# Sorted expert tiles with the weights as the stationary operand and the turned row as the moving one

**Profile.** The page is one execution under the profiler, slowest core; times in us unless marked ns, Lnnn a source line. Parts: engine busy times, 40 slices in busy tenths (PEclk is TensorE's granted clock), DMA queues, the critical chain, the costliest instruction groups (busy, mean ns, idle before and its releaser), DMA issues.

```text
span 658.0 us, 16853 instructions
## 1 busy us (share of the span) xinstructions
PE 582.7 (89%) x5165; PEld 380.6 (58%) x5165; DVE 437.7 (67%) x1829; ACT 395.5 (60%) x781; POOL 275.6 (42%) x350
## 2 busy tenths in 40 slices
PE   2876258999999999999999999999999899999970
PEld 0322135667676667667667666766766556666640
DVE  6889227577668668678777777776775774555533
ACT  5987024677677677667767766777676222444430
POOL 5466300640681661570471372172062530455550
PEclk9988758999999999999999999999999999999995
DMA  2598931452444433434443343455455763233308
GB/s 48 111 201 209 226 121 51 142 168 95 160 128 140 156 127 119 148 123 129 129 147 120 112 170 128 93 190 139 148 170 177 240 222 88 75 108 105 112 15 255
DMA packets 75487, 91.19 MB, mean 139 GB/s; under 512 B 10496, under 2 KB 59394, under 8 KB 75437
## 3 DMA queue, kind: packets, MB, share of 16 engines
q1 hardware_dynamic: 71628, 82.14, 42.9%
q0 software_dynamic: 3808, 8.43, 3.7%
HBM read 53.26 MB, written 27.77 MB: 123 GB/s over the span
## 4 chain that ended last, share of the span: by engine, by line
PE 63%; DVE 10%; issue 8%; POOL 8%; DMA 6%; SPq 3%; ACT 1%; DVEq 0%; POOLq 0%
PE turned_bank L1484 23%; PE y_bank L1501 12%; PE score_bank L1468 8%; POOL routed_out L819 7%; PE turned_bank L1487 6%; DMA xt<-in_L_attn_x_dram 2%; DMA bias<-biased 2%; PE misc L1448 2%; PE misc L1436 2%; DVE probs L1273 2%; PE turned_bank L1675 2%; DVE biased L1284 2%; PE score_bank L1660 1%; PE misc L1527 1%; PE misc L1511 1%
## 5 line engine op out<-in xcount | busy, mean ns | idle before, releaser
L1132 DVE CUSTOM_DVE_ANT_0 biased<-score_bank,bias 128x512 f32<-128x512 f32 (+3 forms) x512 | 227.8, 486 | 94.6 <-PE score_bank L1468 58.8
L845 ACT ACTIVATE probs<-turned_bank 128x512 f32<-128x512 f32 (+1 forms) x384 | 182.5, 525 | 96.4 <-PE turned_bank L1484 96.4
L1484 PE MATMUL turned_bank<-ident,biased 128*128 128x128 f32 x1280 | 220.4, 285 | 0.2 <-ACT biased L852 0.2
L1484 PEld LDWEIGHTS turned_bank<-ident,biased 128*128 128x128 f32 x1280 | 157.3, 142 | 32.5 <-issue 19.7
L1487 PE MATMUL turned_bank<-neg_ident,rowmax 128*128 128x128 bf16 x768 | 151.5, 221 | 0.0
L852 ACT ACTIVATE biased<-biased,neg_max 128x512 f32<-128x512 f32 x128 | 92.5, 723 | 24.6 <-DVE neg_max L1140 24.5
L1468 PE MATMUL score_bank<-kf,qf 48*128 48x512 bf16 (+3 forms) x512 | 72.2, 305 | 25.2 <-DMA kf<-feature_terms 18.3
L1487 PEld LDWEIGHTS turned_bank<-neg_ident,rowmax 128*128 128x128 bf16 x768 | 85.2, 111 | 0.0
L1501 PE MATMUL y_bank<-probs,vaug 128*32 128x512 f32 (+3 forms) x1024 | 82.0, 438 | 0.0
L1468 PEld LDWEIGHTS score_bank<-kf,qf 48*128 48x128 bf16 x512 | 27.8, 94 | 80.9 <-issue 35.0
L819 POOL DMA_INDIRECT routed_out<-biased,bias x47 | 45.9, 978 | 55.6 <-DVE biased L1404 52.0
(11 more groups left out here) (224 smaller groups left out, 822.1 us busy)
## 6 DMA issues: line engine op xcount, KB each, us to landing
qf<-feature_terms SPq DMA_DIRECT2D x64, 192.0 KB
kf<-feature_terms SPq DMA_DIRECT2D x64, 192.0 KB
bias<-biased SPq DMA_DIRECT2D x10, 640.0 KB, 6.5
feature_terms<-parts SPq DMA_DIRECT2D x16, 384.0 KB, 4.2
bias<-sorted_rows SPq DMA_DIRECT2D x47, 128.5 KB, 2.1
feature_terms<-parts SPq DMA_DIRECT2D x16, 256.0 KB, 4.2
bias<-_L_ffn_gate_up_proj_dram SPq DMA_DIRECT2D x16, 256.0 KB, 4.8
bias<-later SPq DMA_DIRECT2D x6, 640.0 KB, 5.5
```

Of the source, the lines that this page charges most:

```text
L845: act.activation(probs[:, c0:c0 + n], turned_bank[k][:, 0:n], ACT.Exp).then_inc(turned_free, 1)
L1132: last = V.tensor_tensor_reduce(out=biased[:, s, OFF[i]:OFF[i] + n], in0=score_bank[k][:, c0:c0 + n], in1=bias_v[:, head_of(h), OFF[i]:OFF ...
L1484: last = mm(dst, biased[:, s, OFF[i] + j * P:OFF[i] + j * P + P], ident[:, :], is_transpose=True, start=True, stop=(i == NQ - 1))
```

**Timings so far.**

| what | value |
|---|---|
| median of 3 runs | 659.47 us (657.07 to 660.22) |
| profiled execution, its own time | 659.73 us |
| span of its profile | 658.0 us |
| TensorE busy | 582.7 us, 89% of the span |
| VectorE busy | 437.7 us, 67% |
| ScalarE busy | 395.5 us, 60% |
| GpSimd busy | 275.6 us, 42% |
| `up` of the sorted tiles (L1739), TensorE | 51.0 us in 94 matmuls |
| row turns of the sorted tiles (L1728), TensorE | 12.8 us in 47 |

**Task.**

```python
x = hidden_states.reshape(-1, h)              # 4096 x 128
logits = x @ w_router.T                       # 16 experts
_, top_idx = jax.lax.top_k(logits, 1)
mask = jax.nn.one_hot(top_idx, E).sum(axis=1)
scores = jax.nn.sigmoid(logits) * mask
masked_inputs = scores.T[:, :, None] * x[None, :, :]
gate_up = jnp.einsum('eth,ehf->etf', masked_inputs, gate_up_proj)   # 128 -> 2 x 256
gate, up = jnp.split(gate_up, 2, axis=-1)
expert_out = jnp.einsum('etf,efh->eth', up * jax.nn.silu(gate), down_proj)  # 256 -> 128
out = shared + expert_out.sum(axis=0)
```

**Change tried.** The `up` matmuls of a sorted tile swap their operands: the expert's weights are stationary, in four pieces of 128 columns, and the turned rows move. The result in the bank is then turned already (features on the partitions, tokens along the columns), so `act_h`, `turn_act`, `copy_actT` and two semaphores are dropped, and `gate_up` writes `act_hT` at once, in three buffers. The stationary operand comes from two fixed buffers (`w_now`), into which ScalarE copies the 128 x 512 weights of the tile's expert, up to four tiles ahead, once `up` of two tiles before has read the buffer. The numbers of the experts are read into registers of ScalarE and TensorE for twelve tiles at a time; TensorE uses them for `down` alone.

```diff
@@ -220,9 +220,9 @@
         w_dn_all = ffn_view(E * 2 * C).rearrange("p (e n) -> p e n", e=E)
         row_in = ffn_view(RING * ROW).rearrange("p (k c) -> p k c", k=RING)
         rowT = yTd[:, 0:2 * P].rearrange("p (k c) -> p k c", k=2)
-        gated = ffn_view(2 * F).rearrange("p (k c) -> p k c", k=2)
-        act_h = ffn_view(3 * F).rearrange("p (k c) -> p k c", k=3)
-        act_hT = ffn_view(2 * F).rearrange("p (k c) -> p k c", k=2)
+        gated = ffn_view(3 * F).rearrange("p (k c) -> p k c", k=3)
+        act_hT = ffn_view(3 * F).rearrange("p (k c) -> p k c", k=3)
+        w_now = [yT[:, :], y_nat[:, :, :].rearrange("p i c -> p (i c)")]
         sh_gated = ffn_view(2 * T).rearrange("p (a c) -> p a c", a=2)
         sh_act = ffn_view(4 * T).rearrange("p (k a c) -> p k a c", k=2, a=2)
         biased_flat = biased[:, :, :].rearrange("p s n -> p (s n)")
@@ -400,8 +400,7 @@
         up_ready = sem("up_ready")
         gate_done = sem("gate_done")
         act_ready = sem("act_ready")
-        actT_ready = sem("actT_ready")
-        actT_copied = sem("actT_copied")
+        w_now_ready = sem("w_now_ready")
         down_ready = sem("down_ready")
         out_copied = sem("out_copied")
         row_sent = [sem(f"row_sent{k}") for k in range(RING)]
@@ -1001,20 +1000,37 @@
             def gate(t, k):
 
                 act.wait_ge(up_ready, t + 1)
-                act.activation(gated[:, k % 2, :], score_bank[k % 3][:, 0:F], ACT.Silu).then_inc(gate_done, 1)
-
-            def copy_actT(t, k):
-                act.wait_ge(actT_ready, t + 1)
-                act.activation(act_hT[:, k % 2, :], turned_bank[1][:, 0:F], ACT.Copy).then_inc(actT_copied, 1)
-
+                act.activation(gated[:, k % 3, :], score_bank[k % 3][:, 0:F], ACT.Silu).then_inc(gate_done, 1)
+
+            def experts(t0):
+
+                return nc.values_load_multi_w_load_instructions(
+                    table[0:1, 0, t0:min(t0 + RING, TILES)], engines=[mybir.EngineType.Activation], min_val=0, max_val=E - 1,
+                    skip_runtime_bounds_check_because="a count of experts, cut to E - 1")[1]
+
+            def hold_weights(t, e):
+
+                if t >= 2:
+                    act.wait_ge(up_ready, t - 1)
+                act.activation(w_now[t % 2], w_up_all[:, ds(e, 1), :].rearrange("p a n -> p (a n)"), ACT.Copy)\
+                   .then_inc(w_now_ready, 1)
+
+            act.wait_ge(table_ready, 1)
+            act.wait_ge(w_loaded, 16 * 2 * E)
+            e = experts(0)
+            hold_weights(0, e[0])
+            hold_weights(1, e[1])
             gate(0, 0)
+            hold_weights(2, e[2])
             gate(1, 1)
-            copy_actT(0, 0)
+            hold_weights(3, e[3])
             for t in range(TILES):
                 if t + 2 < TILES:
                     gate(t + 2, t + 2)
-                if t + 1 < TILES:
-                    copy_actT(t + 1, t + 1)
+                if t + 4 < TILES:
+                    if (t + 4) % RING == 0:
+                        e = experts(t + 4)
+                    hold_weights(t + 4, e[(t + 4) % RING])
 
 
         @block.vector
@@ -1394,7 +1410,7 @@
 
             def gate_up(t, k):
                 dve.wait_ge(gate_done, t + 1)
-                V.tensor_tensor(act_h[:, k % 3, :], gated[:, k % 2, :], score_bank[k % 3][:, F:2 * F], ALU.mult)\
+                V.tensor_tensor(act_hT[:, k % 3, :], gated[:, k % 3, :], score_bank[k % 3][:, F:2 * F], ALU.mult)\
                  .then_inc(act_ready, 1)
 
             def out_sorted(t, k):
@@ -1728,32 +1744,27 @@
                 mm(turned_bank[0][:, 0:P], row_in[:, k, 0:C], ident[:, :], is_transpose=True, start=True, stop=True)\
                     .then_inc(rowT_ready, 1)
 
-            def expert_of(t):
+            def experts(t0):
 
                 return nc.values_load_multi_w_load_instructions(
-                    table[0:1, 0, ds(t, 1)], engines=[mybir.EngineType.PE], min_val=0, max_val=E - 1,
-                    skip_runtime_bounds_check_because="a count of experts, cut to E - 1")[1][0]
-
-            def up(t, k, e):
+                    table[0:1, 0, t0:min(t0 + RING, TILES)], engines=[mybir.EngineType.PE], min_val=0, max_val=E - 1,
+                    skip_runtime_bounds_check_because="a count of experts, cut to E - 1")[1]
+
+            def up(t, k):
                 pe.wait_ge(rowT_copied, t + 1)
-                mm(score_bank[k % 3][:, :], rowT[:, k % 2, :],
-                   w_up_all[:, ds(e, 1), :].rearrange("p a n -> p (a n)"), start=True, stop=True).then_inc(up_ready, 1)
-
-            def turn_act(t, k):
+                pe.wait_ge(w_now_ready, t + 1)
+                for a in range(4):
+                    last = mm(score_bank[k % 3][:, a * P:a * P + P], w_now[k % 2][:, a * P:a * P + P], rowT[:, k % 2, :],
+                              start=True, stop=True)
+                last.then_inc(up_ready, 1)
+
+            def down(t, k, e):
 
                 pe.wait_ge(act_ready, t + 1)
-                for a in range(2):
-                    last = mm(turned_bank[1][:, a * P:a * P + P], act_h[:, k % 3, a * P:a * P + P], ident[:, :],
-                              is_transpose=True, start=True, stop=True)
-                last.then_inc(actT_ready, 1)
-
-            def down(t, k, e):
-
-                pe.wait_ge(actT_copied, t + 1)
                 if t >= 2:
                     pe.wait_ge(out_copied, t - 1)
                 for a in range(2):
-                    last = mm([y_bank, misc][k % 2][:, 0:C], act_hT[:, k % 2, a * P:a * P + P],
+                    last = mm([y_bank, misc][k % 2][:, 0:C], act_hT[:, k % 3, a * P:a * P + P],
                               w_dn_all[:, ds(e, 1), a * C:a * C + C].rearrange("p a n -> p (a n)"),
                               start=(a == 0), stop=(a == 1))
                 last.then_inc(down_ready, 1)
@@ -1763,24 +1774,22 @@
             turn_row(0)
             sh_down(7)
             pe.wait_ge(w_loaded, 16 * 2 * E)
-            e = [expert_of(0), expert_of(1)]
+            e = experts(0)
             pe.wait_ge(rowT_copied, 1)
             turn_row(1)
-            up(0, 0, e[0])
+            up(0, 0)
             pe.wait_ge(rowT_copied, 2)
             turn_row(2)
-            up(1, 1, e[1])
+            up(1, 1)
             pe.wait_ge(sh_added, B - 1)
-            turn_act(0, 0)
             for t in range(TILES):
                 if t + 2 < TILES:
-                    e.append(expert_of(t + 2))
-                    up(t + 2, t + 2, e[t + 2])
+                    up(t + 2, t + 2)
                 if t + 3 < TILES:
                     turn_row(t + 3)
-                down(t, t, e[t])
-                if t + 1 < TILES:
-                    turn_act(t + 1, t + 1)
+                if t and t % RING == 0:
+                    e = experts(t)
+                down(t, t, e[t % RING])
 
 
 # ---- launch: one core; inputs and output as the reference has them ----
```

**Predicted.** TensorE was taken to set the pace, with most gain lost to waiting for VectorE's row copy. Period 2.2 us and drain about 1.2 gained, batches perhaps 1 lost: about 2.5 us less, 657.0 us, range 651.5 to 661.0.

**Outcome.** The kernel needs nearly the same time, 0.37% less.

| what | before | after |
|---|---|---|
| median | 657.7 us (16 runs) | 655.56 us (654.31 to 657.58, 16 runs) |
| ratio after / before | | 0.9963, 95% interval 0.995 to 0.9976 |
| span of the profiled execution | 658.0 us | 655.5 us |
| time from one row turn to the next, steady | 1.70 us | 1.65 us |
| first to last row turn | 554.48 to 633.07, 78.59 us | 554.41 to 631.10, 76.69 us |

The change takes 2.4 us off (0.0037 x 657.7), with a 95% interval of 1.6 to 3.3 us. (Before was run again beside it, so its median moved from 659.47 to 657.7 us.)

A forecast was written before the change was run, and what follows sets the result against it.

The forecast's parts named there:

- Up takes 0.89 us as eight short matmuls: TensorE, each sorted tile: up's eight short matmuls with own weight loads start 0.111 us apart, 0.89 us instead of 0.93.
- Without the wait a tile would take 1.45 us, worth 11 us: TensorE, sorted tiles: undisturbed, turn 0.11, down 0.45 and up 0.89 make 1.45 us, worth 11 us over 47 tiles.
- Up starts 0.75 us after its row's turn: TensorE, each tile: up waits for VectorE's row copy, so the period is 1.64 to 1.66 us, 2.2 us gained.
- ScalarE's copy of the weights stays out of the way: ScalarE, each tile: 0.38 + about 0.60 us of work fits inside the period, its copy two tiles ahead.
- In the kernel before, the copy is hidden: Kernel before, each tile: down and the activation turns fill 0.77 us, so VectorE's copy of the turned row is hidden.
- The drain, from the last row turn to the last scatter, gives 1.2 us: Kernel's end: last down no longer waits for turn and copy; GpSimd's 1.28 us per scatter leaves about 1.2 us gained.
- The batches of twelve may cost 1 us: TensorE: loading twelve experts' numbers at once may cost 1 us in all.
- The strongest way to a slower end: TensorE: each batch stalls its queue over 1.5 us, or idle gaps cost granted clock, giving 663 us; chance of slower 0.13.

**Why the prediction was right, and where its steps missed.**

The steps named here, row turn, `up` and `down`, are TensorE's for each sorted tile. The kernel became 2.4 us faster because a tile went from 1.70 to 1.65 us, and no more than that because a new wait took the place of the work removed. The swap takes the two turns of the activation (0.22 us) off TensorE per tile. Those turns had stood between the turn of a row and the `up` that needs it, and had filled part of the time that VectorE's copy of that row takes. Without them TensorE waits 0.20 us per tile for the copy, as against 0.07 before. With the row turn of the changed kernel moved ahead of the `up` of the tile before, the wait was gone, the tile took 1.45 us and the kernel 649.13 us. With two unused turns put back in the old place the tile took only 0.02 us more, 1.67 us, and the kernel 656.7 us. With nothing left between row turn and `up` the tile took 2.10 us and the kernel 675.89 us in one run, and the profile names VectorE's copy as what `up` waited for. Together they show the cause.

Point by point:

- **Up takes 0.89 us as eight short matmuls.** Right: 0.89 us with and without a wait ahead of it. The weight loads, 0.19 us each, overlap with the matmuls and don't set the pace. The Trainium skill, "TensorE: Matmul & The Clock Gate", section "Step-by-step: what each phase is for", says that the weights of the next matmul can be loaded while one runs; the rows here agree, with a spacing of 0.111 us between matmuls that each have a load of their own.
- **Without the wait a tile would take 1.45 us, worth 11 us.** The period is right: 1.45 us with the row turn moved ahead of up. In its trace first to last row turn took 11.3 us less than in the kernel before (67.29 against 78.59). Its median was only 8.3 us lower (0.0126 x 658), and what makes the difference wasn't found. 0.25 x 47 is 11.8; the 11 fits 44 steady tiles.
- **Up starts 0.75 us after its row's turn (0.60 until VectorE's copy has ended, 0.16 from there to up), so the period is 1.64 to 1.66 us.** Right in mechanism and size: 0.76 us and 1.65 us. This step carried the forecast: 43 steady periods x 0.05 = 2.1 us. But that the size came out is in part luck. The 0.16 us was read from the last down of the kernel before, from the end of ScalarE's copy (637.51) to the start of down's record (637.67). That record was the long one too (a group of four of 0.71 us, against 0.61 without a wait), so the columns there came about 0.26 us after the copy. By that count the period would be 0.60 + 0.26 + 0.89 = 1.75 us, and the kernel slower. In the changed kernel the record starts only 0.06 us after VectorE's copy, and its columns come at 0.16. Why the two handovers differ by 0.10 us wasn't tried.
- **ScalarE's copy of the weights stays out of the way.** Right for the steady tiles: a copy ends at 601.91, and the weight load of the up that reads it starts at 603.11. Missed for one tile: after ScalarE's batch of eleven numbers up waited for the copy, 0.08 us here (the tile of 1.73 us) and 0.43 us with the row turn moved ahead of up.
- **In the kernel before, the copy is hidden.** Wrong by 0.07 us per tile. The prediction read up's 0.93 us from start to start as up's own time; 0.86 of it was work and 0.07 a wait. Moving only the row turn in the kernel before took 3.2 us off, and its period fell to 1.63 us. The total of the forecast didn't suffer, since both were in the 1.70 us, but it is why a tile without any wait saves 0.18 us (1.63 to 1.45) and not 0.25.
- **The drain, from the last row turn to the last scatter, gives 1.2 us.** Wrong: 0.18 us. TensorE's drain did shorten by 1.45 us (last row turn to last down: 4.60 to 3.15), but the end hangs on GpSimd's scatters. The forecast did count 1.28 us for each, but not where they stood: the last three started 1.28 and 1.42 us apart in the kernel before (636.78, 638.06, 639.48), so a faster TensorE could bring them together by 0.14 us and no more. It brought them together by 0.13, and the other 0.05 is the third last one, 3.66 us after the last row turn where it was 3.71.
- **The batches of twelve may cost 1 us.** The mechanism was right, the size is 0.6 us: with TensorE's numbers loaded singly the tile of 2.14 us fell to 1.65, that of 1.73 us too, and first to last row turn took 76.06 us instead of 76.69.
- **Not foreseen:** 0.4 us at the start (2.62 against 2.21 us between the third and fourth row turn). Half of it are the two turns themselves, 0.22 us, which in these first tiles no wait for a row replaces; the rest is the balance of waits on both sides, not separated here.
- **The strongest way to a slower end**, a stall of over 1.5 us per batch or a lower granted clock, did not come: the longest stall was about 0.69 us (down's group starts 0.56 us late, at 619.72, and is 0.13 us longer than without a wait), of which 0.49 lengthened the tile, and the clock stayed 1.00 in the windows from 580 to 620 us.

The terms of the two traces add up: 2.1 (period) + 0.4 (start) - 0.6 (the tiles of 2.14 and 1.73 us) + 0.2 (drain) = 2.1 us. Another 0.1 lies ahead of the first row turn and 0.35 behind the last scatter (18.52 against 18.17 us), where the change touches nothing; that makes the 2.5 us between the spans (658.0 and 655.5). The forecast of 2.5 us less (its terms give 2.4) meets the measured 2.4 us also because two of its terms, drain and batches, were too large with opposite signs. Its 657.0 us was counted from 659.47, and the kernel before measured 657.7 us beside the changed one's 655.56.

**What to carry to other kernels.**

Before taking work off the busiest engine, ask what that work covers: find for each wait of the engine what stands between the instruction that starts the other engine's part and the one that needs it, and compare that with the other engine's latency. Here 0.76 us from the row turn to up's first columns had to be covered (about 0.84 in the kernel before), and the change cut the cover from 0.77 to 0.56. That leaves a wait of 0.20 us where it had left 0.07. Putting the turn ahead of the up of the tile before brings the cover to 1.56 us (600.96 to 602.52 in its trace) for the price of one moved call and one wait for the bank. When a handover between engines is read from rows, count to the first columns and not to the start of a record: the group's length tells the two apart. Take a drain's gain from the spacing of the last instructions on the engine that ends last, and not from the engine that got faster.

**What the runs showed of the hardware that was not expected.**

TensorE can be shown as busy for 20.00 of 20 us and still wait 0.20 us in every 1.65, because each matmul record is 0.27 us long and its columns take 0.11. In these traces such a wait shows in two places: in the group, 1.16 us for eight matmuls instead of 1.06, and in the longest record of the line, 378 against a median of 275 ns. The view of up's line in the changed kernel, durations in ns as least, median and most:

```profile
L1757 PE MATMUL score_bank<-later x376: 274/275/378, 556.4 to 632.6; 128*128 128x128 f32 x188
```

Of TensorE's three later batches of experts' numbers, that for the last eleven tiles was the dearest in every kernel that had them: the tile grew by 0.49 us in the changed kernel, 0.44 with the row turn moved ahead of up, 0.67 with the two added turns, 0.73 with nothing between row turn and up. Those for tiles 12 and 24 lengthened no tile in the first two, and cost 0.18 and 0.17 us in the third and 0.46 and 0.28 in the fourth. Why the last costs more stays open.
